# A three-layer graph attention kernel: W2 three chunks behind W1, and VectorE's work of a step in another order

## The chip, the cores and the metric

One core of one Trainium2 chip. The time is the device time of one launch in microseconds, the median of the runs shown. Beside it stands one execution that the profiler recorded. The engines are TensorE (PE in the rows, its weight loads PEld), VectorE (DVE), ScalarE (ACT), GpSimd (POOL) and SyncE (SP, which issues DMAs).

## The reference

64 graphs of 128 nodes with 256 features. The input is normalised and clipped at zero, three layers follow, and the input is added at the end. In numpy's words:

```python
x = relu(layernorm(x_in))
for l in range(3):
    si, sj = x @ attn_w[l, :256], x @ attn_w[l, 256:]
    s = leaky(si[:, :, None] + sj[:, None, :] + attn_b[l], 0.2)
    attn = softmax(where(adj + eye > 0, s, -inf))
    h = layernorm(x + attn @ x, g1[l], beta1[l])             # LN1
    ff = gelu(h @ W1[l] + b1[l]) @ W2[l] + b2[l]             # 256 -> 1024 -> 256
    x = layernorm(h + ff, g2[l], beta2[l])                   # LN2
out = x_in + x
```

All of it is float32. The two dense products keep their precision by splitting each operand into a high and a low part and adding three products (hi x hi, hi x lo, lo x hi).

## The kernel before

The 64 graphs are 16 groups (`ITEMS`) of 4 (`GPI`), so a group is 512 tokens. There are 3 x 16 = 48 steps, numbered 0 to 47 through the layers, and step n does the feed-forward part of group n. All x lives in SBUF (`xs`) from layer to layer. The program of each engine is written by hand: each has a `body(l, i, p)` for a step, run by `steps` (L196), which unrolls the first and the last steps of each layer and loops over those between, two at a time. The order of the instructions on an engine is the order of that code, and the engines meet at semaphores alone.

A step walks over the `KH` = 8 chunks of the hidden width, c = 0 to 7. For a chunk:

- TensorE, `w1` (L887): six products of 512 columns into one of two PSUM buffers `U`. It waits until the GELU of two chunks ago has read its buffer (`gelu_done`).
- ScalarE, `gelu` (L471): the GELU of `U` twice, once as float32 `G` (two buffers) and once as `Ghi` (four buffers).
- `split_g`: `Glo` = G - Ghi, on VectorE (L646), for chunks 0 and 7 on GpSimd (L359, `POOL_CHUNKS`). The GELU two chunks later waits for it, as it writes the same `G`.
- TensorE, `w2` (L904): twelve products of 256 columns into `F`, which collects the group's output. It waits for `Ghi` and `Glo` of its chunk. `LAG` says how many chunks W2 is behind W1; the last `LAG` chunks of a group are done in the next step.

Around these eight chunks a step carries the other stages of its neighbours, each placed behind some chunk c. For the next group, n + 1: the softmax weights are transposed (`transpose_e`, TensorE c = 0), copied by ScalarE, multiplied with x (`aggregate`, c = 1), and VectorE adds x (`residual`, L624) and takes LN1's statistics (`statistics1` L635, `aggregate1` L640). GpSimd makes the scale and the shift out of them in four small operations (`rstd1`, L327), ScalarE applies them (`normalise1`, L440), TensorE transposes the result (`transpose_h`, L880, behind chunk 5), and ScalarE writes h's parts out of PSUM (`affine_h`, L447), GpSimd its low part (`split_h`, L351). W1 of the next step reads those. `h_rows` (L656, chunk 7) makes h + b2 for the residual in two whole-group operations (L659 by g1, L661 the added rows); that of group n + 1 is at the end of step n. For n + 2: `scores` on VectorE (c = 0) and `exps` on ScalarE (L413, behind GELU(2)); they need another ScalarE table than the GELU, so a table is loaded ahead of them and another behind. For n + 3: `dots` (L543), eight products with a sum each, whose sj part goes to DRAM (`store_sj`) and comes back as a row for every partition (`load_sj`). For n - 1: `residual2` (L666) adds h to F once all its W2 chunks are done, then `statistics2`, `aggregate2`, `centre2` and `finish2` (L673 to L696) are LN2 and write x, with a square root by GpSimd between (`rstd`, L320). In layer 0 a step also takes in a new group (`statistics0`, `aggregate0`, `mask`, `scale_mask`, `minus_mean`, and ScalarE's `features`), in layer 2 GpSimd adds the input to the finished group (`output`, L374) ahead of its split of chunk 7.

The order on VectorE in a step is the code's L757 to L819; on ScalarE L499 to L531; on TensorE L941 to L952; on GpSimd L380 to L393.

## Time and profile before

| | us |
|---|---|
| median of 3 runs | 1390.94 (1390.1 to 1391.72) |
| the profiled execution | 1388.28 |
| its span | 1386.3 |
| busy: TensorE / VectorE / ScalarE / GpSimd | 1259.2 / 1258.3 / 990.4 / 552.8 |
| mean granted TensorE clock | 0.984 of full speed |

The span runs from the first to the last instruction that the profiler saw. A row of a timeline gives the start in the span, the time that it took, the engine, the line, the operation with output and inputs, how many were merged, and in brackets how long the engine stood idle ahead of it and what ended the wait. Spans of neighbouring instructions overlap a little, since the next one starts before the one ahead has drained.

### The profile page before, as it was taken

Reading aid. Unit: us, or ns where it says so; the run is one execution under the profiler, and the core shown is the slowest. Engines: PE = TensorE matmul, PEld = TensorE weight load, DVE = VectorE, ACT = ScalarE, POOL = GpSimd, SP = SyncE. Lnnn points to the kernel's source line nnn. Section 1 sums busy time; section 2 is a strip of 40 time slices with the busy share of each in tenths; the row PEclk is TensorE's granted clock in tenths of the full one; section 3 lists DMA queues with packets and bytes.
Section 4 is the critical chain, followed back from the end, with each engine's and each line's share of the span. In section 5 each row is a group of like instructions: output and inputs, shape, how many; then the busy total and the mean of one; then the engine's idle time right before and its main releaser. Section 6 shows DMA issues by size and latency. Waiting matters only on the chain.

```text
span 1386.3 us, 26643 instructions
## 1 busy us (share of the span) xinstructions
PE 1259.2 (91%) x7880; PEld 1116.0 (80%) x7880; DVE 1258.3 (91%) x3123; ACT 990.4 (71%) x1758; POOL 552.8 (40%) x541
## 2 busy tenths in 40 slices
PE   1799989998999989999999999998999998999997
PEld 1688878887888878888888888887888878888886
DVE  6899999999999999989998998999889898899877
ACT  3777887778777876776677677776766677666673
POOL 3353334333433343333234333333455344554453
PEclk9899999999999999999999999999999999999999
DMA  6211111011200012000000000000112111111102
GB/s 182 60 33 45 41 33 36 30 53 30 99 9 8 16 30 91 8 15 8 8 8 15 8 8 17 9 9 9 46 39 68 38 38 38 45 58 48 38 31 76
DMA packets 58474, 51.30 MB, mean 37 GB/s; under 512 B 13616, under 2 KB 51376, under 8 KB 58416
## 3 DMA queue, kind: packets, MB, share of 16 engines
q1 hardware_dynamic: 44880, 38.17, 8.9%
q10 hardware_dynamic: 13536, 12.42, 3.3%
q8 instruction: 29, 0.48, 0.1%
q14 instruction: 29, 0.24, 0.1%
HBM read 42.09 MB, written 8.48 MB: 36 GB/s over the span
## 4 chain that ended last, share of the span: by engine, by line
DVE 49%; issue 21%; PE 16%; ACT 10%; DVEq 3%; ACTq 1%; DMA 1%; POOL 0%; SPq 0%
DVE Glo L649 8%; PE F L925 8%; DVE junk L556 6%; DVE r L659 5%; PE U L900 5%; DVE st L638 4%; DVE st L676 4%; DVE t L604 3%; DVE F L670 3%; DVE t L611 2%; DVE ssc L592 2%; DVE r L631 2%; ACT Ghi L481 2%; ACT G L479 2%; ACT Hhi L454 2%
## 5 line engine op out<-in xcount | busy, mean ns | idle before, releaser
L925 PE MATMUL F<-W2hi,Ghi 128*128 128x256 f32 x1536 | 440.7, 287 | 64.6 <-DVE Glo L649 60.7
L479 ACT ACTIVATE G<-U,b1c 128x512 f32<-128x512 f32 x384 | 264.5, 689 | 312.5 <-PE U L900 299.6
L925 PE MATMUL F<-W2hi,Glo 128*128 128x256 f32 x1536 | 429.9, 280 | 0.0
L925 PE MATMUL F<-W2lo,Ghi 128*128 128x256 f32 x1536 | 429.8, 280 | 0.0
L925 PEld LDWEIGHTS F<-W2hi,Ghi 128*128 128x128 f32 x1536 | 290.1, 189 | 103.1 <-DVE Glo L649 69.3
L649 DVE TENSOR_TENSOR Glo<-G,Ghi 128x512 fp32r<-128x512 f32 x288 | 227.5, 790 | 82.3 <-ACT Ghi L481 70.8
L925 PEld LDWEIGHTS F<-W2lo,Ghi 128*128 128x128 f32 x1536 | 290.9, 189 | 11.6
L925 PEld LDWEIGHTS F<-W2hi,Glo 128*128 128x128 f32 x1536 | 291.2, 190 | 0.0
L900 PE MATMUL U<-Hhi,W1hi 128*128 128x512 f32 x768 | 259.5, 419 | 19.6 <-ACT Ghi L481 19.3
L481 ACT ACTIVATE Ghi<-U,b1c 128x512 fp32r<-128x512 f32 x384 | 263.1, 685 | 0.0
L900 PE MATMUL U<-Hhi,W1lo 128*128 128x512 f32 x768 | 240.5, 395 | 0.0
L900 PE MATMUL U<-Hlo,W1hi 128*128 128x512 f32 x768 | 239.9, 394 | 0.0
L331 POOL TENSOR_TENSOR ve<-mv,epsc 128x4 f32<-128x4 f32 x48 | 12.8, 268 | 460.3 <-DVE mv L643 460.3
L356 POOL TENSOR_TENSOR Hlo<-hT,Hhi 128x512 fp32r<-128x512 f32 x96 | 148.0, 1557 | 117.5 <-ACT Hhi L454 112.1
L361 POOL TENSOR_TENSOR Glo<-G,Ghi 128x512 fp32r<-128x512 f32 x96 | 171.5, 1790 | 52.1 <-ACT Ghi L481 52.0
L900 PEld LDWEIGHTS U<-Hhi,W1lo 128*128 128x128 f32 x768 | 145.6, 190 | 32.7
L900 PEld LDWEIGHTS U<-Hlo,W1hi 128*128 128x128 f32 x768 | 145.0, 189 | 32.8
L900 PEld LDWEIGHTS U<-Hhi,W1hi 128*128 128x128 f32 x768 | 122.0, 192 | 29.8 <-ACT Ghi L481 25.8
L556 DVE SCALAR_TENSOR_TENSOR junk<-xs,rows 128x256 bf16<-128x256 f32 x384 | 138.2, 425 | 0.8 <-DMA ab<-in_L_gnn_attn_b_dram 0.5
L444 ACT ACTIVATE r<-r,nmr,rs 128x256 f32<-128x256 f32 x192 | 99.5, 593 | 25.5 <-POOL nmr L336 25.3
L661 DVE TENSOR_TENSOR r<-r,rows 128x1024 f32<-128x1024 f32 x48 | 103.5, 2156 | 1.7
L419 ACT ACTIVATE e<-t,negm 128x128 f32<-128x128 f32 x192 | 98.5, 515 | 8.0 <-DVE negm L616 7.4
(67 smaller groups left out, 1814.2 us busy)
## 6 DMA issues: line engine op xcount, KB each, us to landing
xin<-in_x_dram SPq DMA_DIRECT2D x32, 512.0 KB, 3.8
t<-sj_dram ACTq DMA_DIRECT2D x46, 256.0 KB, 3.2
out_dram<-xs SPq DMA_DIRECT2D x15, 512.0 KB, 4.6
adjin<-in_adj_dram SPq DMA_DIRECT2D x16, 256.0 KB, 3.9
W1raw<-in_L_gnn_W_dram SPq DMA_DIRECT2D x3, 1024.0 KB, 8.3
W2raw<-in_L_gnn_W_dram SPq DMA_DIRECT2D x3, 1024.0 KB, 10.8
rows<-in_L_gnn_attn_w_dram SPq DMA_DIRECT2D x3, 256.0 KB, 5.0
rows<-in_L_gnn_g_dram SPq DMA_DIRECT2D x6, 128.0 KB, 4.8
```

What stands on the lines that cost most here:

```text
L356: nc.gpsimd.tensor_tensor(Hlo[p][:, k, :], hT[:, k, :], Hhi[p][:, k, :].bitcast(F32), ALU.subtract).then_inc(h_lo, 1)
L361: nc.gpsimd.tensor_tensor(Glo[c % 4][:, :], G[:, c % 2, :], Ghi[c % 4][:, :].bitcast(F32), ALU.subtract).then_inc(glo_pool, 1)
L419: nc.scalar.activation(e[:, q, :], t[:, :, q], ACT.Exp, bias=negm[:, q:q + 1], accum_out=den[:, q:q + 1]).then_inc(exp_done, 1)
L444: nc.scalar.activation(r[p][:, q, :], r[p][:, q, :], ACT.Identity, bias=nmr1[:, q:q + 1], scale=rs1[:, q:q + 1]).then_inc(n1_done, 1)
L479: nc.scalar.activation(G[:, c % 2, :], U[:, c % 2, :], ACT.Gelu, bias=b1c[:, l, c:c + 1]).then_inc(gelu_done, 1)
L481: nc.scalar.activation(Ghi[c % 4][:, :], U[:, c % 2, :], ACT.Gelu, bias=b1c[:, l, c:c + 1]).then_inc(gelu_done, 1)
L556: nc.vector.scalar_tensor_tensor(out=junk[:, k % 2, :], in0=xs[:, g, q, :], scalar=1.0, in1=row(l, a), op0=ALU.mult, op1=ALU.mult, accum_o ...
L649: nc.vector.tensor_tensor(Glo[c % 4][:, :], G[:, c % 2, :], Ghi[c % 4][:, :].bitcast(F32), ALU.subtract).then_inc(glo_ready, 1)
L659: nc.vector.tensor_tensor(r[p][:, :, :], r[p][:, :, :], row4(l, G1), ALU.mult).then_inc(hres_steps, 1)
L661: nc.vector.tensor_tensor(r[p][:, :, :], r[p][:, :, :], row4(l, CB), ALU.add).then_inc(hres_steps, 1)
L900: last = nc.tensor.matmul(U[:, c % 2, :], w[:, k, cols], h[:, k, :], start=(at_ == 0), stop=(at_ == len(pairs) - 1))
L925: last = nc.tensor.matmul(F[:, p, b, d0:d0 + D], g[:, toks], w[:, c, :], start=(c == 0 and q % PER == 0 and at_ == 0), stop=(c == KH - 1 a ...
```

## The change

`LAG` goes from 2 to 3: TensorE does W2 of chunk c behind W1 of chunk c + 3. On ScalarE `normalise1` moves from behind GELU(3) to behind GELU(4), and `store_sj` with the weights' parts from behind GELU(4) to behind GELU(5). On VectorE `dots` is cut in portions of its four graphs q (`qs`): two graphs behind chunk 1, one behind chunk 3, one behind chunk 4. `residual2` and `residual` move from chunk 1 to chunk 2, `statistics1` from chunk 1 and `aggregate1` from chunk 2 to chunk 3, `statistics2` from 2 to 4, `aggregate2` and `centre2` from 3 to 5, `finish2` from 4 to 6. The waits for `bn1` and `bn2` move with them.

```diff
-LAG = 2
+LAG = 3
...
-                    if c == 3:
+                    if c == 4:
                         if nxt is not None:
                             normalise1(nxt, 1 - p)
-                    if c == 4:
+                    if c == 5:
                         if last is not None:
                             store_sj(last, group(l, i, 3))
...
-            def dots(m, g, l):
+            def dots(m, g, l, qs=range(GPI)):
...
-                    if c == 2 and nxt is not None:
-                        dve.wait_ge(bn1, GPI * (nxt + 1))
-                    if c == 3 and prev is not None:
+                    if c == 5 and prev is not None:
                         dve.wait_ge(bn2, GPI * (prev + 1))
...
                     if c == 1:
+                        if last is not None:
+                            dots(last, group(l, i, 3), layer(l, i, 3), range(2))
+                    if c == 2:
                         if prev is not None:
                             residual2(prev, 1 - p)
                         if nxt is not None:
                             residual(nxt, group(l, i, 1), 1 - p)
+                        if last_of_layer(l, i):
+                            w1_lo(l + 1, 0, 2)
+                    if c == 3:
+                        if first_of_layer(l, i):
+                            w2_lo(l, 4, 5)
+                        if nxt is not None:
                             statistics1(nxt, 1 - p)
-                    if c == 2:
+                            dve.wait_ge(bn1, GPI * (nxt + 1))
+                        if last is not None:
+                            dots(last, group(l, i, 3), layer(l, i, 3), range(2, 3))
                         if nxt is not None:
                             aggregate1(nxt)
-                        if last_of_layer(l, i):
-                            w1_lo(l + 1, 0, 2)
-                        if first_of_layer(l, i):
-                            w2_lo(l, 4, 5)
+                    if c == 4:
                         if last is not None:
-                            dots(last, group(l, i, 3), layer(l, i, 3))
+                            dots(last, group(l, i, 3), layer(l, i, 3), range(3, GPI))
                         if prev is not None:
                             statistics2(prev, 1 - p)
-                    if c == 3 and prev is not None:
-                        aggregate2(prev)
-                        centre2(prev, group(l, i, -1), 1 - p, layer(l, i, -1))
-                    if c == 4:
-                        if prev is not None:
-                            finish2(prev, group(l, i, -1), layer(l, i, -1))
...
                     if c == 5:
+                        if prev is not None:
+                            aggregate2(prev)
+                            centre2(prev, group(l, i, -1), 1 - p, layer(l, i, -1))
...
+                    if c == 6:
+                        if prev is not None:
+                            finish2(prev, group(l, i, -1), layer(l, i, -1))
```

The order on VectorE in a step, from the split of chunk 1 (L649 is `split_g`, L670 `residual2`, L631 `residual`, L638 and L643 LN1's statistics and their aggregation, L556 the dots, L676 LN2's statistics; the line numbers are those of the kernel before). Before:

```order
L649 TENSOR_TENSOR Glo<-G,Ghi 128x512
L670 TENSOR_TENSOR F<-F,r 128x1024
L631 SCALAR_TENSOR_TENSOR r<-T,rden,xs 128x256 x4
L638 BN_STATS st<-r 128x6 x4
L649 TENSOR_TENSOR Glo<-G,Ghi 128x512
L643 BN_AGGR mv<-st 128x2 x4
L556 SCALAR_TENSOR_TENSOR junk,sij<-xs,rows 128x256 x8
L676 BN_STATS st<-F 128x6 x4
L649 TENSOR_TENSOR Glo<-G,Ghi 128x512
```

and with the change, from the same split:

```order
L649 TENSOR_TENSOR Glo<-G,Ghi 128x512
L556 SCALAR_TENSOR_TENSOR junk,sij<-xs,rows 128x256 x4
L649 TENSOR_TENSOR Glo<-G,Ghi 128x512
L670 TENSOR_TENSOR F<-F,r 128x1024
L631 SCALAR_TENSOR_TENSOR r<-T,rden,xs 128x256 x4
L649 TENSOR_TENSOR Glo<-G,Ghi 128x512
L638 BN_STATS st<-r 128x6 x4
L556 SCALAR_TENSOR_TENSOR junk,sij<-xs,rows 128x256 x2
L643 BN_AGGR mv<-st 128x2 x4
L649 TENSOR_TENSOR Glo<-G,Ghi 128x512
L556 SCALAR_TENSOR_TENSOR junk,sij<-xs,rows 128x256 x2
L676 BN_STATS st<-F 128x6 x4
```

The splits in the second list are those of chunks 1, 2, 3 and 4. LN1's statistics (L638) stood ahead of the split of chunk 2 and now stand behind that of chunk 3; their aggregation (L643) stood ahead of the split of chunk 3 and now stands behind it too.

The order on ScalarE from GELU(3) on (L479 and L481 are the two halves of a GELU, L444 `normalise1`, L426 `store_sj`, L454 `affine_h`):

```order
 L479 ACTIVATE G<-U,b1c 128x512
 L481 ACTIVATE Ghi<-U,b1c 128x512
-L444 ACTIVATE r<-r,nmr,rs 128x256 x4
-L479 ACTIVATE G<-U,b1c 128x512
-L481 ACTIVATE Ghi<-U,b1c 128x512
-L426 DMA sj_dram<-sij 128x4
-L479 ACTIVATE G<-U,b1c 128x512
-L481 ACTIVATE Ghi<-U,b1c 128x512
+L479 ACTIVATE G<-U,b1c 128x512
+L481 ACTIVATE Ghi<-U,b1c 128x512
+L444 ACTIVATE r<-r,nmr,rs 128x256 x4
+L479 ACTIVATE G<-U,b1c 128x512
+L481 ACTIVATE Ghi<-U,b1c 128x512
+L426 DMA sj_dram<-sij 128x4
```

`normalise1` moves behind GELU(4), and the small store behind GELU(5), right ahead of `affine_h`, which stays.

## Rows read from the trace of the kernel before

**Rows 1.** Windows: busy us (x instructions) of PE, PEld, DVE, ACT, POOL, clock; page's W2 group
```profile
644.00:671.00 27.00, 25.85 (x165) 22.95 (x164) 24.59 (x62) 19.82 (x36) 9.53 (x10) 1.00 0.03 10
...
L925 PE MATMUL F<-W2hi,Ghi 128*128 128x256 f32 x1536 | 440.7, 287 | 64.6 <-DVE Glo L649 60.7
```

**Rows 2.** Timeline of VectorE: h_rows' first operation for groups 1, 16, 32, 46
```profile
72.25 1.21 DVE L659 TENSOR_TENSOR r<-r,rows 128x1024 f32<-128x1024 f32 x1
...
486.82 2.32 DVE L659 TENSOR_TENSOR r<-r,rows 128x1024 f32<-128x1024 f32 x1
...
920.77 2.31 DVE L659 TENSOR_TENSOR r<-r,rows 128x1024 f32<-128x1024 f32 x1
...
1327.23 3.41 DVE L659 TENSOR_TENSOR r<-r,rows 128x1024 f32<-128x1024 f32 x1
```

**Rows 3.** Timeline of TensorE, step 22: W1(2), W1(5), W2(3), transposes of h, next W1(2)
```profile
660.20 0.82 PE L900 MATMUL U<-Hhi,W1hi 128*128 128x512 f32 x2
...
669.34 0.74 PE L900 MATMUL U<-Hhi,W1hi 128*128 128x512 f32 x2 [0.50 <-ACT Ghi L481]
...
671.71 0.39 PE L925 MATMUL F<-W2hi,Ghi 128*128 128x256 f32 x1 [0.70 <-DVE Glo L649]
...
673.21 1.04 PE L884 MATMUL T<-ident,r 128*128 128x128 f32 x8
...
687.17 0.82 PE L900 MATMUL U<-Hhi,W1hi 128*128 128x512 f32 x2
```

**Rows 4.** Timeline of ScalarE, same step: table load, Ghi(3), GELU(4), first affine_h
```profile
663.27 1.28 ACT L419 ACT_TABLE_LOAD   x1
...
668.61 0.68 ACT L481 ACTIVATE Ghi<-U,b1c 128x512 fp32r<-128x512 f32 x1
...
671.14 0.68 ACT L479 ACTIVATE G<-U,b1c 128x512 f32<-128x512 f32 x1
...
673.85 0.78 ACT L454 ACTIVATE hT<-T,be1c,g1c 128x512 f32<-128x512 f32 x1 [0.30 <-PE T L884]
```

**Rows 5.** Timeline of VectorE, same step
```profile
652.25 1.21 DVE L659 TENSOR_TENSOR r<-r,rows 128x1024 f32<-128x1024 f32 x1
...
655.62 0.17 DVE L621 RECIPROCAL rden<-den 128x4 f32<-128x4 f32 x1
...
660.48 0.68 DVE L649 TENSOR_TENSOR Glo<-G,Ghi 128x512 fp32r<-128x512 f32 x1
...
664.19 1.39 DVE L638 BATCH_NORM_STATS2 st<-r 128x6 f32<-128x256 f32 x4
...
665.73 0.69 DVE L649 TENSOR_TENSOR Glo<-G,Ghi 128x512 fp32r<-128x512 f32 x1
...
666.62 0.40 DVE L556 SCALAR_TENSOR_TENSOR junk<-xs,rows 128x256 bf16<-128x256 f32 x1
...
674.10 1.67 DVE L695 SCALAR_TENSOR_TENSOR xs<-xs,rs,rows 128x256 f32 x4
...
677.82 1.50 DVE L649 TENSOR_TENSOR Glo<-G,Ghi 128x512 fp32r<-128x512 f32 x1 [1.45 <-ACT Ghi L481]
```

**Rows 6.** Timeline of GpSimd, same step: first and last of LN1's four small operations
```profile
666.79 0.29 POOL L331 TENSOR_TENSOR ve<-mv,epsc 128x4 f32<-128x4 f32 x1 [9.85 <-DVE mv L643]
...
668.65 0.20 POOL L336 TENSOR_TENSOR nmr<-nm,rs 128x4 f32<-128x4 f32 x1
```

**Rows 7.** Timelines of VectorE and GpSimd, layer 2: h_rows' first operation, output addition
```profile
1036.59 3.42 DVE L659 TENSOR_TENSOR r<-r,rows 128x1024 f32<-128x1024 f32 x1
...
1036.07 2.85 POOL L378 TENSOR_TENSOR xs<-xs,xin 128x1024 f32 x1
```

**Rows 8.** Windows of layer 2, columns as in rows 1
```profile
1027.00:1030.40 3.40, 1.37 (x10) 1.37 (x11) 3.26 (x12) 3.40 (x8) 0.98 (x2) 0.96 0.02 1
1030.40:1033.30 2.90, 2.90 (x14) 2.80 (x13) 2.90 (x8) 1.85 (x4) 0.23 (x1) 0.50 0.00 0
1033.30:1037.00 3.70, 3.70 (x23) 3.23 (x23) 1.39 (x3) 2.64 (x5) 3.51 (x3) 0.97 0.29 71
```

More of the change, by code:

```diff
@@ L548, in dots @@
                     dve.wait_ge(s_rows2, 16 * 6)
-                for q in range(GPI):
+                for q in qs:
                     if l == 0:
@@ L808, in body @@
                             w2_lo(l, 5, KH)
-                    if c == 6 and new is not None:
-                        scale_mask(new)
+                    if c == 6:
+                        if prev is not None:
+                            finish2(prev, group(l, i, -1), layer(l, i, -1))
+                        if new is not None:
+                            scale_mask(new)
                     if c == KH - 1:
```

## The prediction

> **What bounds the kernel now.** I read the busy times of one stretch as long as a step first: of 27.00 us TensorE is busy 25.85 and VectorE 24.59, at full clock, while ScalarE has 7 us to spare [rows 1]. So no engine has much to give but ScalarE, and the question is which wait closes a step. The page's group of W2 products names one: 60.7 us in all behind VectorE's Glo [rows 1]. The starts of the first of the two row operations of h_rows (L659), one for each step, give the steps their lengths [rows 2]: 15 steps in 486.82 - 72.25 = 414.6 us (layer 0 but its first step), 16 in 434.0 (layer 1), 14 in 406.5 (layer 2 up to step 45). A step of layer 1 takes 27.0 us (W1(2) to W1(2), 660.20 to 687.17) [rows 3].
>
> Then the timeline of TensorE over one such step [rows 3]. The reader is to see two waits. W1 of chunk 5 (669.34) stands for ScalarE's GELU of chunk 3, and the W2 behind it (671.71, chunk 3 with a lag of two) stands for VectorE's low part Glo. From W1(5) to that W2 are 2.37 us, where a W1 without a wait takes about 1.4, so this wait costs 1.0 us a step. The first wait is ScalarE's doing: between the GELUs of chunks 2 and 3 it has the exponentials and two table loads, from 663.27, so that Ghi(3) ends at 668.61 + 0.68 = 669.29 [rows 4], and nothing on ScalarE can pull it forward, as GELU(2) stands ahead of the exponentials and needs W1(2). I count from the start of W1(2), 660.20: the exponentials start at 3.07, Ghi(3) ends at 9.09, the transposes of h (L884) start at 13.01, and the next W1(2) starts at 687.17, which is 13.96 behind the transposes.
>
> **What the change does to this.** *The lag.* W2(c) stands behind W1(c+3). At the place of the wait it is now W2(2), whose Glo is long there; the 1.0 us goes. The wait of W1(5) for Ghi(3) stays: the same three W1 and three W2 pieces lie between W1(2) and W1(5). The W2 work, 12 matrix products a chunk, is the same in all, so nothing else comes off TensorE.
>
> *The order on VectorE.* The expensive line is that statistics1 and aggregate1 of the next group, which stood ahead of split_g(2) and ahead of split_g(3), now both stand behind split_g(3). That split waits for Ghi(3), and Ghi(3) comes behind the exponentials, at 9.09. Until now GpSimd had LN1's sums at 666.79, that is 6.6, and its chain (666.79 to 668.85) [rows 6] ran beside the exponentials: it was hidden. Now it follows them. Laid out from the rows, with the duration that each piece has there:
>
> - Ghi(3) ends: 9.09.
> - split_g(3) and the four aggregations: 665.73 to 666.62 takes both, 0.89 [rows 5].
> - statistics1 with the drain behind it: 664.19 to 665.73, 1.54.
> - two dots at most 0.40 each [rows 5], 0.80.
> - GpSimd's four small operations and the hand-over: 668.85 - 666.79 = 2.06, and 0.1: 2.15 [rows 6].
> - normalise1: ScalarE from the end of Ghi(3), 669.29, to 671.14, and 0.1 to its own end [rows 4]: 2.0 with its start. GELU(4), now ahead of it, fits in the wait (1.2 us against 5 from Ghi(3) to GpSimd's last operation).
> - hand-over to TensorE: 0.1.
>
> That is 9.09 + 0.89 + 1.54 + 0.80 + 2.15 + 2.0 + 0.1 = 16.6 for the start of the transposes, in place of 13.0. What is behind them on TensorE (W1(6), the W2 pieces, W1(7), the next step's W1(0), W1(1), its two other T jobs) stays 13.96, and only then comes the W1(2) that starts the circle again. So it is a closed circle of 16.6 + 13.96 = **30.6 us a step**, through all four engines. TensorE reaches the transposes at 9.14 + 1.4 + 1.5 = 12.0 and idles for 4.6 us.
>
> *What else moves.* The dots (eight, in three portions) cost the same and fill the wait of VectorE. residual2 moves a chunk later, as the last W2 of the previous step does; it ends with residual by about 8, ahead of 9.09. store_sj moves behind GELU(5), load_sj stays behind affine_h some 2.7 us later, time for the 2 KB store to land. aggregate2, centre2 and finish2 move to chunks 5 and 6. This makes a second circle: exponentials to Ghi(3) 6.02; as above to the end of normalise1 7.4; GELU(5) 1.2 (half of 671.14 to 673.55, as 0.30 ahead of 673.85 is a wait); affine_h and GELU(6) from 673.85 to 677.82, 4.0 [rows 4, 5]; split_g(6), stretched beside GpSimd, 1.5; finish2 1.7; the row operations 652.25 to 655.62, 3.4; from the reciprocal to the maximum 655.62 to 660.48, 4.9 [rows 5]; and back to the exponentials. Sum 30.1, in layer 0 with the mask's work 30.4: just under the first. In layer 2 GpSimd's addition of the output lies beside the row operation and makes it 3.42 in place of 1.21 [rows 7]; finish2 now releases that output right ahead of the row operations, so the 2.2 us stay, and this circle gives **32.3** there. split_h on GpSimd is behind the rstd of the later LN2 now (some 0.9 us), which W1(0) does not yet feel.
>
> *The sum without the clock.* Layer 0: 15 x 30.6 - 414.6 = +44.4, and its first step +3.6. Layer 1: 16 x 30.6 - 434.0 = +55.6. Layer 2: 14 x 32.3 - 406.5 = +45.7. Step 46 has no exponentials: about +1.5. The tail: one more W2 chunk behind the last W1, the same work, 0 (bounds -1 and +1.4, a W2 piece). Together +151: 1539 for the profiled execution.
>
> *The clock.* A place in layer 2 shows what an idle TensorE costs: busy 1.37 of 3.40 us, then granted 0.50 (1.2 in place of 2.4 GHz) for the whole of 2.90 us of work, with traces of it on both sides [rows 8]. Lost: 0.5 x 2.90 + 0.04 x 3.40 + 0.03 x 3.70 = 1.7 us. In layer 1 idle stretches of about 0.7 and 1.0 us left the clock at 1.00 [rows 1]. 4.6 us of idle are more than at that place, so I expect a fall in each step, and all that it costs lies on the first circle, on the transposes and what follows. The bounds are 0 and 1.7 a step. I take 1.5, near the row, a little less because part of the slow stretch may pass in the idle time. Layers 0 and 1: 32 x 1.5 = +48; layer 2 has 32.3 from the other circle already (30.6 + 1.5 = 32.1): 0.
>
> Sum: 1388.3 + 151 + 48 = 1587. The profiled execution is 2.7 below the median of the runs, so **1590**.
>
> **Rivals.**
>
> *The clock holds* (chance 0.20). The row shows a fall after shorter idle, but with two idle stretches close together; one long one might pass. Then 1539 + 2.7, about 1542.
>
> *VectorE's row operations are slowed in every layer* (0.12). The first of them takes 1.21 in layer 1 and 3.42 beside GpSimd's output in layer 2 [rows 5, 7]. In the changed step GpSimd starts split_h later and the chunk-7 Glo later, so both may cover the first row operation. Then the second circle is 30.1 + 2.2 = 32.3 in all layers, and with the clock's falls, which it partly covers, the time is 1590 to 1625. The Trainium skill ("GPSIMD Engine Reference", Specifications) says that GpSimd shares its SBUF interfaces with VectorE, with contention for instructions with two SBUF inputs. Both row operations are of that kind, so by that rule they would be slow in all layers and the step 32.3 us. The trace agrees as far as those two rows go; nothing yet shows GpSimd beside the first operation in layers 0 and 1, so I leave it a rival.
>
> *It gets faster* (0.04). One mechanism: ScalarE works through the exponentials early enough that Ghi(3) comes before VectorE needs it; then LN1's statistics are still in time and only the 1.0 us of the W2 wait is left to count. It decides at one point: the transposes must be ready at 12.0, and my layout has 16.6. The exponentials with their table loads, 663.27 to 0.6 ahead of 668.61, are about these 4.6 us. So it would need nearly all of them to run before W1(2), which the order on ScalarE does not allow. If it did: 1388.3 - 47 x 1.0 + 2.7 = 1344.
>
> *The lag matters and the late statistics do not show* (0.01), since some other wait lets both cancel: 1391.
>
> **Numbers.** Forecast (circle through the late statistics, with the clock): 0.63, own range 1565 to 1615. 0.2% is about what a measurement of this kernel can tell from no change. Slower 0.95, same 0.01, faster 0.04. The range 1532 to 1625 holds the forecast, the clock that holds and most of the second rival.
>
> **What would show it.** In the changed profile: ScalarE's normalise1 waits about 4 us for GpSimd behind GELU(4) (before: hardly); TensorE's transposes L884 wait for ScalarE some 4.6 us in each of 46 steps, and the 60.7 us of W2 behind Glo [rows 1] are mostly gone; VectorE idles about 1 us or more ahead of split_g(3); the L659 starts lie 30.6 to 32.5 apart; the granted clock is 0.94 to 0.97 over nearly every step. Wrong would be: steps of 26 to 27 us, or LN1's aggregation done before the exponentials end.

## The result, and the profile after

The changed kernel takes 1643.31 us (median of 4 runs, 1641.02 to 1644.63) beside 1390.52 for the kernel before: 1.1816 times as long, 95% interval 1.1796 to 1.1837. The forecast had the direction and the mechanism, with 1590 us in a range of 1532 to 1625; the time lies 53 us above the forecast and 18 above the range.

The page of the changed kernel, its first lines, the granted clock in 40 slices, and four groups:

```profile
span 1639.1 us, 26681 instructions
...
PE 1346.8 (82%) x7880; PEld 1201.9 (73%) x7880; DVE 1246.4 (76%) x3123; ACT 996.7 (61%) x1758; POOL 541.4 (33%) x541
...
PEclk8899889998999899988999899989998999989998
...
L649 DVE TENSOR_TENSOR Glo<-G,Ghi 128x512 fp32r<-128x512 f32 x288 | 212.7, 739 | 333.3 <-ACT Ghi L481 333.1
...
L931 PE MATMUL F<-W2hi,Ghi 128*128 128x256 f32 x1536 | 442.7, 288 | 2.4 <-POOL Glo L361 2.4
...
L890 PE MATMUL T<-ident,r 128*128 128x128 f32 x384 | 93.2, 423 | 227.6 <-ACT r L444 227.6
...
L444 ACT ACTIVATE r<-r,nmr,rs 128x256 f32<-128x256 f32 x192 | 99.5, 589 | 219.0 <-POOL nmr L336 219.0
```

Beside [rows 1]: the wait of W2 for VectorE's Glo is gone (2.4 us in all, on GpSimd), as the lag was to bring. In its place TensorE stands 227.6 us at the transposes of h for ScalarE, ScalarE 219.0 us at normalise1 for GpSimd's `nmr`, and VectorE 333.1 us at its splits for the GELU. The clock is 0.909 in place of 0.984.

One step of layer 1, as in [rows 3 to 6]. TensorE: W1(2), W1(5), the transposes of h, the next W1(2):

```profile
850.63 0.58 PE L906 MATMUL U<-Hhi,W1hi 128*128 128x512 f32 x1
...
859.76 0.50 PE L906 MATMUL U<-Hhi,W1hi 128*128 128x512 f32 x1 [0.49 <-ACT Ghi L481]
...
867.65 0.69 PE L890 MATMUL T<-ident,r 128*128 128x128 f32 x2 [4.83 <-ACT r L444]
...
884.22 0.58 PE L906 MATMUL U<-Hhi,W1hi 128*128 128x512 f32 x1
```

ScalarE: table load of the exponentials, Ghi(3), the first normalise1 with its wait, the first affine_h:

```profile
853.69 1.28 ACT L419 ACT_TABLE_LOAD   x1
...
859.02 0.68 ACT L481 ACTIVATE Ghi<-U,b1c 128x512 fp32r<-128x512 f32 x1
...
865.53 0.60 ACT L444 ACTIVATE r<-r,nmr,rs 128x256 f32<-128x256 f32 x1 [4.66 <-POOL nmr L336]
...
868.80 0.78 ACT L454 ACTIVATE hT<-T,be1c,g1c 128x512 f32<-128x512 f32 x1
```

VectorE: residual, split_g(3), statistics1, the dots behind it, aggregate1, centre2:

```profile
855.86 1.66 DVE L631 SCALAR_TENSOR_TENSOR r<-T,rden,xs 128x256 f32<-128x256 f32 x4 [0.32 <-DVE F L670]
...
859.74 0.69 DVE L649 TENSOR_TENSOR Glo<-G,Ghi 128x512 fp32r<-128x512 f32 x1 [2.22 <-ACT Ghi L481]
...
860.35 1.40 DVE L638 BATCH_NORM_STATS2 st<-r 128x6 f32<-128x256 f32 x4
...
862.02 0.43 DVE L556 SCALAR_TENSOR_TENSOR junk<-xs,rows 128x256 bf16<-128x256 f32 x1 [0.28 <-DVE st L638]
...
862.72 0.38 DVE L643 BATCH_NORM_AGGREGATE mv<-st 128x2 f32<-128x6 f32 x4
...
869.74 1.66 DVE L687 SCALAR_TENSOR_TENSOR xs<-F,mv,rows 128x256 f32 x4
```

GpSimd: the first and the last of LN1's four small operations:

```profile
863.17 0.55 POOL L331 TENSOR_TENSOR ve<-mv,epsc 128x4 f32<-128x4 f32 x1 [15.82 <-DVE mv L643]
...
865.29 0.20 POOL L336 TENSOR_TENSOR nmr<-nm,rs 128x4 f32<-128x4 f32 x1
```

The circle of the forecast can be read off. W1(2) starts at 850.63. Ghi(3) ends at 859.02 + 0.68 = 859.70, 9.07 later (9.09 before). VectorE has stood ready since the end of residual (857.52) and waits 2.22 us for it. split_g(3) runs from 859.74, the statistics from 860.35, the dots from 862.02, the aggregation from 862.72 to 863.10, GpSimd from 863.17 to 865.49, normalise1 from 865.53, the transposes from 867.65: 17.02 behind W1(2), where they were at 13.01.

The lengths of the steps, VectorE's first row operation for groups 1, 16, 32 and 46, as in [rows 2]:

```profile
76.70 1.22 DVE L659 TENSOR_TENSOR r<-r,rows 128x1024 f32<-128x1024 f32 x1
...
576.62 1.22 DVE L659 TENSOR_TENSOR r<-r,rows 128x1024 f32<-128x1024 f32 x1
...
1108.08 1.21 DVE L659 TENSOR_TENSOR r<-r,rows 128x1024 f32<-128x1024 f32 x1
...
1571.76 1.22 DVE L659 TENSOR_TENSOR r<-r,rows 128x1024 f32<-128x1024 f32 x1
```

Layer 0 without its first step takes 499.9 us (414.6 before), layer 1 531.5 (434.0), steps 32 to 45 463.7 (406.5). That is +85, +97 and +57; step 0 adds 4.5, step 46 5.6 and the tail 2.6, together 252.8, the difference of the spans.

TensorE's timeline, taken apart at W1(2) and at the transposes, means in us:

| steps | kernel | W1(2) to transposes | transposes to next W1(2) | step |
|---|---|---|---|---|
| 1 to 15 | before | 13.27 | 14.42 | 27.70 |
| | changed | 16.98 | 16.22 | 33.20 |
| 16 to 31 | before | 13.16 | 13.96 | 27.13 |
| | changed | 17.02 | 16.23 | 33.25 |
| 32 to 45 | before | 14.49 | 14.51 | 29.00 |
| | changed | 17.00 | 16.17 | 33.17 |

The column up to the transposes is the circle's new part. The one behind them should have stayed at 13.96 by the forecast, but for the clock. It grew by 2.3 us in layer 1, and windows of the same step say why (columns as in [rows 1]):

```profile
862.00:866.40 4.40, 0.82 (x7) 0.62 (x6) 3.67 (x17) 0.87 (x2) 2.16 (x4) 0.99 0.00 0
866.40:872.90 6.50, 5.25 (x19) 4.67 (x20) 2.62 (x9) 5.73 (x11) 2.98 (x4) 0.50 0.13 41
872.90:878.00 5.10, 5.10 (x33) 4.61 (x33) 4.37 (x7) 1.93 (x4) 1.80 (x2) 0.98 0.00 0
```

TensorE stands idle for 4.83 us, the clock falls to 0.50 (1.2 in place of 2.4 GHz) while it still stands, and then stays there for 6.5 us, 5.25 of them with work: 2.6 us lost. In the place that the forecast went by the slow stretch was 2.90 us long [rows 8].

### The profile page after: what moved, and what is told of

It reads as the page before. It is cut to its first block, busy times and chain, and to the rows that moved or that the text cites. A ratio compares the mean times of both kernels' runs of the same rounds, so it can differ in the third digit from the quotient of the medians.

```text
span 1639.1 us, 26681 instructions
## 1 busy us (share of the span) xinstructions
PE 1346.8 (82%) x7880; PEld 1201.9 (73%) x7880; DVE 1246.4 (76%) x3123; ACT 996.7 (61%) x1758; POOL 541.4 (33%) x541
## 4 chain that ended last, share of the span: by engine, by line
PE 38%; issue 29%; ACT 13%; POOL 10%; DVE 7%; ACTq 1%; DMA 1%; DVEq 0%; POOLq 0%; SPq 0%
PE U L906 17%; PE F L931 12%; PE T L890 4%; PE T L881 3%; ACT e L419 3%; POOL rs L334 3%; ACT r L444 3%; DVE st L638 3%; ACT Ghi L481 2%; POOL Glo L361 2%; ACT L479 2%; ACT L419 1%; POOL Hlo L356 1%; DVE junk L556 1%; POOL ve L331 1%
## 5 line engine op out<-in xcount | busy, mean ns | idle before, releaser
L479 ACT ACTIVATE G<-U,b1c 128x512 f32<-128x512 f32 x384 | 263.8, 687 | 379.0 <-PE U L906 351.0
L649 DVE TENSOR_TENSOR Glo<-G,Ghi 128x512 fp32r<-128x512 f32 x288 | 212.7, 739 | 333.3 <-ACT Ghi L481 333.1
L931 PEld LDWEIGHTS F<-W2hi,Ghi 128*128 128x128 f32 x1536 | 300.8, 196 | 18.8 <-issue 3.0
L931 PEld LDWEIGHTS F<-W2lo,Ghi 128*128 128x128 f32 x1536 | 299.6, 195 | 16.2
L906 PE MATMUL U<-Hhi,W1hi 128*128 128x512 f32 x768 | 281.1, 450 | 25.9 <-ACT Ghi L481 25.6
L890 PE MATMUL T<-ident,r 128*128 128x128 f32 x384 | 93.2, 423 | 227.6 <-ACT r L444 227.6
L481 ACT ACTIVATE Ghi<-U,b1c 128x512 fp32r<-128x512 f32 x384 | 261.8, 682 | 0.0
L331 POOL TENSOR_TENSOR ve<-mv,epsc 128x4 f32<-128x4 f32 x48 | 24.9, 518 | 703.7 <-DVE mv L643 703.7
L906 PE MATMUL U<-Hhi,W1lo 128*128 128x512 f32 x768 | 256.2, 417 | 0.0
L906 PE MATMUL U<-Hlo,W1hi 128*128 128x512 f32 x768 | 254.6, 415 | 0.0
L890 PEld LDWEIGHTS T<-ident,r 128*128 128x128 f32 x384 | 74.1, 221 | 237.4 <-ACT r L444 237.4
L444 ACT ACTIVATE r<-r,nmr,rs 128x256 f32<-128x256 f32 x192 | 99.5, 589 | 219.0 <-POOL nmr L336 219.0
L906 PEld LDWEIGHTS U<-Hhi,W1lo 128*128 128x128 f32 x768 | 157.6, 205 | 37.5
L556 DVE SCALAR_TENSOR_TENSOR junk<-xs,rows 128x256 bf16<-128x256 f32 x384 | 144.8, 424 | 10.5 <-DVE st L638 9.5
L356 POOL TENSOR_TENSOR Hlo<-hT,Hhi 128x512 fp32r<-128x512 f32 x96 | 129.9, 1374 | 5.6 <-ACT Hhi L454 5.5
```

The lines of the kernel that those rows point to most:

```text
L356: nc.gpsimd.tensor_tensor(Hlo[p][:, k, :], hT[:, k, :], Hhi[p][:, k, :].bitcast(F32), ALU.subtract).then_inc(h_lo, 1)
L444: nc.scalar.activation(r[p][:, q, :], r[p][:, q, :], ACT.Identity, bias=nmr1[:, q:q + 1], scale=rs1[:, q:q + 1]).then_inc(n1_done, 1)
L479: nc.scalar.activation(G[:, c % 2, :], U[:, c % 2, :], ACT.Gelu, bias=b1c[:, l, c:c + 1]).then_inc(gelu_done, 1)
L481: nc.scalar.activation(Ghi[c % 4][:, :], U[:, c % 2, :], ACT.Gelu, bias=b1c[:, l, c:c + 1]).then_inc(gelu_done, 1)
L556: nc.vector.scalar_tensor_tensor(out=junk[:, k % 2, :], in0=xs[:, g, q, :], scalar=1.0, in1=row(l, a), op0=ALU.mult, op1=ALU.mult, accum_o ...
L649: nc.vector.tensor_tensor(Glo[c % 4][:, :], G[:, c % 2, :], Ghi[c % 4][:, :].bitcast(F32), ALU.subtract).then_inc(glo_ready, 1)
```

## Experiments

All ratios are to the kernel before on the same chip. First the attribution, in four kernels.

**The lag alone** (`lag_only`).

```diff
-LAG = 2
+LAG = 3
```

> The kernel before with LAG = 3 alone. Theory (the late LN1 statistics make the new circle of 17.0 + 16.2 us, the lag is innocent): about the time of before, 1380 to 1405; residual2 on VectorE now waits for a W2 that ends 3.0 us behind W1(2) in place of 0.9, and that wait goes straight into LN1 (ready some 2 us later, still ahead of 12.0 plus a little), so steps of layer 1 at 27.0 to 27.4 us. Rival (the lag itself costs, through residual2 and the later W2 chunks): over 1450, with LN1's aggregation late although it stands where it stood.

Measured: 1416.03 us, ratio 1.019 (1.0173 to 1.0207). In most steps of layer 1 the transposes are 13.2 behind W1(2) and the step is 27.5 us long. So the lag is not what costs 250 us, but it took 26, more than the theory said. Groups of the whole execution show where. finish2 (L695) in the kernel before:

```profile
L695 DVE SCALAR_TENSOR_TENSOR xs<-xs,rs,rows 128x256 f32 (+1 forms) x188 | 78.4, 481 | 0.0
```

and with the lag of three W2, finish2 and the transposes:

```profile
L925 PE MATMUL F<-W2hi,Ghi 128*128 128x256 f32 x1536 | 434.5, 283 | 3.1 <-DVE W2lo L708 1.6
...
L695 DVE SCALAR_TENSOR_TENSOR xs<-xs,rs,rows 128x256 f32 (+1 forms) x188 | 134.5, 776 | 0.0
...
L884 PE MATMUL T<-ident,r 128*128 128x128 f32 x384 | 59.0, 303 | 67.5 <-ACT r L444 67.5
```

TensorE's wait has changed its place. W2 stands for 3.1 us in all, where it stood 60.7 us for VectorE's Glo [rows 1], and the transposes stand 67.5 us for ScalarE's normalise1, 7.0 in the kernel before. One step of layer 1 (W1(2) at 678.26) shows the way: residual2 waits 0.88 us for the last W2 of the group before, normalise1 1.97 us for GpSimd, the transposes 1.01 us. From the first transpose to W1(6) are 1.15 us, in place of 0.79, since TensorE now takes the four graphs as ScalarE brings them. So the lag makes LN1 late through residual2, as the rival said, but by little.

The 188 instructions of finish2 take 134.5 us in place of 78.4. They are not what the 26 us are: finish2_behind_split5, below, slows them more and costs 7 us, and in the step above TensorE waits for nothing behind the transposes.

**The late statistics alone** (`ln1_late_only`): the kernel before, lag two.

```diff
                     if c == 1:
...
-                            statistics1(nxt, 1 - p)
                     if c == 2:
-                        if nxt is not None:
-                            aggregate1(nxt)
...
-                            dots(last, group(l, i, 3), layer(l, i, 3))
+                            dots(last, group(l, i, 3), layer(l, i, 3), range(3))
...
+                    if c == 3:
+                        if nxt is not None:
+                            statistics1(nxt, 1 - p)
+                            dve.wait_ge(bn1, GPI * (nxt + 1))
+                        if last is not None:
+                            dots(last, group(l, i, 3), layer(l, i, 3), range(3, GPI))
+                        if nxt is not None:
+                            aggregate1(nxt)
```

> The kernel before, LAG = 2, with statistics1 and aggregate1 behind split_g(3) and one of the four dots between them, nothing else moved. Theory: nearly the whole loss comes back, 1600 to 1650, transposes of h 17.0 us behind W1(2), granted clock near 0.91. Rival (the lag or the other moves carry a good part): 1400 to 1550.

Measured: 1606.15 us, 1.1554 (1.1535 to 1.1574). This move (with it the dots of one graph go in between) brings 216 of the 253 us. The page shows the same three waits:

```profile
L649 DVE TENSOR_TENSOR Glo<-G,Ghi 128x512 fp32r<-128x512 f32 x288 | 207.4, 720 | 301.3 <-ACT Ghi L481 299.1
...
L887 PE MATMUL T<-ident,r 128*128 128x128 f32 x384 | 91.9, 418 | 203.8 <-ACT r L444 203.8
...
L444 ACT ACTIVATE r<-r,nmr,rs 128x256 f32<-128x256 f32 x192 | 99.5, 588 | 250.3 <-POOL nmr L336 250.3
```

**The changed kernel with the statistics early** (`ln1_early_in_after`).

```diff
                     if c == 1:
-                            dots(last, group(l, i, 3), layer(l, i, 3), range(2))
+                            dots(last, group(l, i, 3), layer(l, i, 3), range(1))
                     if c == 2:
...
                             residual(nxt, group(l, i, 1), 1 - p)
+                            statistics1(nxt, 1 - p)
+                            dve.wait_ge(bn1, GPI * (nxt + 1))
+                        if last is not None:
+                            dots(last, group(l, i, 3), layer(l, i, 3), range(1, 2))
+                        if nxt is not None:
+                            aggregate1(nxt)
                     if c == 3:
...
-                            statistics1(nxt, 1 - p)
-                            dve.wait_ge(bn1, GPI * (nxt + 1))
...
-                            aggregate1(nxt)
```

> The changed kernel with statistics1 and aggregate1 back ahead of split_g(3), one of the dots between them, all else as changed. Theory: the transposes come at about 13.0 again (residual2 3.7, residual, statistics, aggregation, 8.9; GpSimd 11.1; normalise1 13.1), steps of about 27.0 in layer 1, no fall of the clock: 1350 to 1400. Rival (the other moves, of normalise1 behind GELU(4) and LN2 to chunks 4 to 6, cost too): above 1430.

Measured: 1487.65 us, 1.0707 (1.0689 to 1.0725). That is outside the theory's range and in the rival's: 156 of the 253 us come back, 97 stay with the other moves. The 216 and the 97 are more than the 253 together, so the two do not simply add. VectorE (split_g(2), residual2, statistics1, aggregate1) of a step whose W1(2) starts at 761.97:

```profile
765.47 0.69 DVE L649 TENSOR_TENSOR Glo<-G,Ghi 128x512 fp32r<-128x512 f32 x1
...
766.08 1.22 DVE L670 TENSOR_TENSOR F<-F,r 128x1024 f32<-128x1024 f32 x1
...
769.20 1.40 DVE L638 BATCH_NORM_STATS2 st<-r 128x6 f32<-128x256 f32 x4
...
771.57 0.37 DVE L643 BATCH_NORM_AGGREGATE mv<-st 128x2 f32<-128x6 f32 x4
```

and ScalarE's normalise1:

```profile
774.59 0.60 ACT L444 ACTIVATE r<-r,nmr,rs 128x256 f32<-128x256 f32 x1 [2.40 <-POOL nmr L336]
```

residual2 and residual stand behind split_g(2) now, as the lag and the change put them. So LN1's aggregation ends at 771.94, 9.97 behind W1(2), and the transposes come at 14.75. The expectation had 13.0: it put residual2 at 3.7 where it starts at 4.1, gave 5.2 us from there to the end of the aggregation where 5.9 were needed, and 2.2 us for GpSimd's operations and the hand-over where they took 2.7. LN1 a chunk later costs even where no GELU is waited for.

**The changed kernel, lag two** (`changed_lag_two`): `LAG = 2`, all else as changed.

> The changed kernel with LAG = 2 again. Theory (the loss is the order on VectorE alone): W2 is not what the transposes wait for, so they stay 17.0 us behind W1(2) and the time stays at 1630 to 1650. Rival (a later W2 carries part of it): below 1610, by the 26 us that the lag alone cost in the kernel before or more.

Measured: 1656.35 us, 1.1909 (1.1885 to 1.1932), in layer 1 17.02 and 16.23 us, as in the changed kernel. Taking the lag back gives nothing. Of the 13 us more 9 lie in layer 2, where the part behind the transposes is 16.85 in place of 16.17; TensorE's waits for GpSimd's Glo are 9.4 us in all, 2.4 in the changed kernel.

Then the two terms of the sum.

**TensorE kept busy** (`warm_in_after`): the changed kernel with products that nothing uses, so it does more work.

```diff
+            def keep_busy(n, p):
+                pe.wait_ge(r_done, GPI * (n + 1))
+                for _ in range(20):
+                    nc.tensor.matmul(T[:, 0, :], Hhi[p][:, 0, 0:P], Hhi[p][:, 0, :], start=True, stop=True)
...
                     if c == 5 and nxt is not None:
+                        keep_busy(nxt, p)
                         transpose_h(nxt, 1 - p)
```

> The changed kernel with 20 idle products of 512 columns on TensorE (about 4.6 us at full clock) ahead of the transposes of h, in a PSUM bank that the transposes then overwrite; they add work and wait only for residual. Theory (2.2 us of each step are the clock's, the circle itself is 31.0): the granted clock stays at 1.00 and the steps are 31.0 us, 1643 - 47 x 2.2 = about 1540. Rival (the clock is a by-product and something else sets the 33.2 us): 1640 or more, as the filler adds work.

Measured: 1554.73 us, 1.1185 (1.1166 to 1.1203). W1(2), the transposes and the next W1(2):

```profile
740.69 0.58 PE L911 MATMUL U<-Hhi,W1hi 128*128 128x512 f32 x1
...
757.71 0.98 PE L895 MATMUL T<-ident,r 128*128 128x128 f32 x7 [0.32 <-ACT r L444]
...
771.74 0.58 PE L911 MATMUL U<-Hhi,W1hi 128*128 128x512 f32 x1
```

and the windows of the two parts of this step:

```profile
740.70:757.70 17.00, 16.22 (x94) 13.84 (x92) 13.29 (x41) 10.51 (x21) 2.17 (x4) 1.00 0.00 0
757.70:771.70 14.00, 13.99 (x91) 12.77 (x92) 11.38 (x21) 9.21 (x15) 7.03 (x6) 1.00 0.07 19
```

17.02 and 14.03: in this step the first part is the same to 0.01 us, the second is what it was before the change but for 0.07, and the clock is at 1.00. The expectation of 1540 was 15 too low, the rival is out. 4.7 us of useless work in each step make the kernel 89 us faster. That splits the loss: 1554.7 - 1390.3 = 164 us for the circle, 1643.3 - 1554.7 = 89 for the clock. Behind the transposes the 45 steps give back 98 us (16.2 to 14.0). Some 9 of them go into a longer first part, 17.51 in place of 17.00 in layer 2 and 17.12 in place of 17.02 in layer 1.

**Half of it** (`ten_in_after`): `range(10)`.

> The changed kernel with 10 idle products on TensorE (2.3 us) ahead of the transposes in place of the 20 that kept the clock up: 2.6 us stay idle. Theory (the loss by the clock grows with the idle stretch): from W1(2) to the transposes 17.0 as before, from the transposes to the next W1(2) between 14.0 and 16.2, about 15; 1580 to 1620. Rival (some work in the stretch is enough to keep the clock): 1555 as with 20. Second rival (any stretch over 2 us costs the full 2.2 us): 1643.

Measured: 1572.45 us, 1.1305 (1.1273 to 1.1337). One step with a fall, W1(2) to transposes and transposes to the next W1(2):

```profile
718.70:735.80 17.10, 13.99 (x84) 12.02 (x82) 13.28 (x41) 10.51 (x21) 2.07 (x4) 1.00 0.00 0
735.80:751.40 15.60, 15.58 (x92) 14.14 (x93) 12.89 (x24) 9.20 (x15) 7.36 (x6) 0.89 0.06 17
```

With 2.3 to 2.6 us idle in every step, six of the 16 steps of layer 1 had such a fall, at 1.3 to 1.6 us each; the other ten took 14.0 behind the transposes. So both rivals are out: the loss is neither gone nor full, a shorter idle stretch makes falls rarer and shorter. The theory had about 15 us in each step and 1580 to 1620; the mean is 14.6, and the time lies 8 us below its range.

**A longer link** (`one_more_dot_in_link`).

```diff
                     if c == 3:
...
-                            dots(last, group(l, i, 3), layer(l, i, 3), range(2, 3))
+                            dots(last, group(l, i, 3), layer(l, i, 3), range(2, GPI))
                         if nxt is not None:
                             aggregate1(nxt)
                     if c == 4:
-                        if last is not None:
-                            dots(last, group(l, i, 3), layer(l, i, 3), range(3, GPI))
```

> The changed kernel with the dots of graph 3 moved into the gap between LN1's statistics and its aggregation, beside those of graph 2: two instructions, 0.70 us, are moved from behind the aggregation to ahead of it, no work is added. Theory (everything between split_g(3) and the aggregation lies on the closed circle): transposes at 17.7 in place of 17.0, every step 0.7 longer or a little more with the clock, 1643 + 46 x 0.7 = about 1675. Rival (VectorE has 8 us of idle time a step, so 0.7 more ahead of the aggregation is hidden): 1640 to 1648.

Measured: 1680.08 us, 1.2079 (1.2053 to 1.2105). Statistics, first dot and aggregation in a step of it:

```profile
711.92 1.40 DVE L638 BATCH_NORM_STATS2 st<-r 128x6 f32<-128x256 f32 x4
...
713.60 0.43 DVE L556 SCALAR_TENSOR_TENSOR junk<-xs,rows 128x256 bf16<-128x256 f32 x1 [0.28 <-DVE st L638]
...
714.99 0.37 DVE L643 BATCH_NORM_AGGREGATE mv<-st 128x2 f32<-128x6 f32 x4
```

VectorE idles for some 9 us in a step of layer 1 of the changed kernel, and still 0.70 us of its own work put ahead of the aggregation makes it 37 us slower. The gap from statistics to aggregation grows from 2.37 (860.35 to 862.72) to 3.07. The transposes move by 0.44 and not by 0.70, mainly because GpSimd's four operations take 1.97 us here, where no dot runs beside them, in place of 2.32. The part behind the transposes adds the rest (16.68 in place of 16.23).

**The exponentials out of the way** (`exps_behind_gelu3`).

```diff
-                    if c == 2 and far is not None:
+                    if c == 3 and far is not None:
                         exps(far)
```

> The changed kernel with the exponentials on ScalarE behind GELU(3) in place of GELU(2). Theory (the statistics are late because they stand behind a split that waits for a GELU behind the exponentials): Ghi(3) ends some 4.7 us sooner, VectorE goes straight from residual (ends near 7.5) into split_g(3), the transposes come at 14.8 in place of 17.0, steps near 30: 1480 to 1530. Rival (the exponentials, 4.7 us of ScalarE, cost the same wherever they stand): 1630 or more.

Measured: 1516.31 us, 1.0907 (1.0874 to 1.094); in layer 1 transposes at 14.8 and steps of 30.0 in the mean. The same work on ScalarE one GELU later gives half of the loss back. So the order, split behind GELU behind exponentials, made LN1 late by half of the loss. The other half is there without it: VectorE goes into split_g(3) with no wait, straight from residual, and the transposes still come 1.7 us later than before.

Last, whether the profile pointed to something faster, and what slowed finish2.

**LN2 alone a chunk later** (`ln2_one_later`), the kernel before otherwise.

```diff
-                    if c == 3 and prev is not None:
+                    if c == 4 and prev is not None:
                         dve.wait_ge(bn2, GPI * (prev + 1))
...
-                        if prev is not None:
-                            statistics2(prev, 1 - p)
-                    if c == 3 and prev is not None:
-                        aggregate2(prev)
-                        centre2(prev, group(l, i, -1), 1 - p, layer(l, i, -1))
+                    if c == 3:
+                        if prev is not None:
+                            statistics2(prev, 1 - p)
                     if c == 4:
                         if prev is not None:
-                            finish2(prev, group(l, i, -1), layer(l, i, -1))
+                            aggregate2(prev)
+                            centre2(prev, group(l, i, -1), 1 - p, layer(l, i, -1))
...
                     if c == 5:
+                        if prev is not None:
+                            finish2(prev, group(l, i, -1), layer(l, i, -1))
```

> The kernel before, LAG = 2, LN1 untouched, with LN2 alone one chunk later: statistics2 behind split_g(3), aggregate2 and centre2 behind split_g(4), finish2 behind split_g(5). Theory: split_g(3) comes 1.4 us sooner, so the wait of W2(3) for it (1.0 us a step in layer 1) goes and the transposes come at 12.0 in place of 13.0: steps of about 26.0 in layer 1, 1 to 1.4 less in layer 2, layer 0 is full on VectorE and stays: 1350 to 1370. Rival (later LN2 delays split_g(6), h_rows and the scores as in the changed kernel): 1390 or more.

Measured: 1416.86 us, 1.0182 (1.0165 to 1.0199). The transposes did come at 12.4 in most steps of layer 1, and then the gain was lost. VectorE's finish2:

```profile
665.26 4.80 DVE L695 SCALAR_TENSOR_TENSOR xs<-xs,rs,rows 128x256 f32 x4
```

and GpSimd's split_h of the same step:

```profile
664.68 3.26 POOL L356 TENSOR_TENSOR Hlo<-hT,Hhi 128x512 fp32r<-128x512 f32 x2 [0.19 <-ACT Hhi L454]
```

finish2 takes 4.80 us here, 1.67 in the kernel before [rows 5]. Three of its four products take 1.52 us each. The third, at 668.14, takes 0.47: it stands in the gap between the end of split_h (667.94) and GpSimd's next operation, Glo of chunk 7 (668.33). Behind finish2 split_g(6) is late, and the next GELU(0) waits 2.45 us for it.

**finish2 alone behind split_g(5)** (`finish2_behind_split5`).

```diff
                     if c == 4:
-                        if prev is not None:
-                            finish2(prev, group(l, i, -1), layer(l, i, -1))
...
                     if c == 5:
+                        if prev is not None:
+                            finish2(prev, group(l, i, -1), layer(l, i, -1))
```

> The kernel before with one move: finish2 behind split_g(5) in place of split_g(4). Theory (VectorE's products of two SBUF operands are slowed while GpSimd computes Hlo; seen in ln2_one_later, 4.80 us for finish2 in place of 1.67): finish2 at 4 to 5 us again, h_rows and the scores later by 1.5 to 3 us a step, 1410 to 1480. Rival (the 4.80 us had to do with the other moves there): finish2 1.67 us and 1385 to 1395, as VectorE waits 1.5 us for GELU(6) behind it anyway.

Measured: 1397.58 us, 1.0057 (1.0041 to 1.0073), between the ranges of the two. The slowing is there by one move:

```profile
L695 DVE SCALAR_TENSOR_TENSOR xs<-xs,rs,rows 128x256 f32 (+1 forms) x188 | 143.3, 823 | 0.0
```

143.3 us in place of 78.4. But the time grows by 7 us alone. By layers, the mean step is 28.55 us in layer 0 (27.70 before), 26.83 in layer 1 (27.13) and 28.87 in layer 2 (29.00). So the cost is in layer 0, and the other two layers gain a little.

**Dots behind split_g(3)**, two of four graphs (`two_dots_behind_split3`) or one (`one_dot_behind_split3`), in the kernel before; here the edit with one.

```diff
-                            dots(last, group(l, i, 3), layer(l, i, 3))
+                            dots(last, group(l, i, 3), layer(l, i, 3), range(3))
                         if prev is not None:
                             statistics2(prev, 1 - p)
+                    if c == 3 and last is not None:
+                        dots(last, group(l, i, 3), layer(l, i, 3), range(3, GPI))
```

> The kernel before, LAG = 2, with the dots of graphs 2 and 3 behind split_g(3) in place of ahead of it; LN2 stays. Theory: split_g(3) comes 1.4 us sooner and the 1.0 us wait of W2(3) goes, LN2's finish stays ahead of most of split_h: 1350 to 1385. Rival (split_h comes 1 us sooner too and falls on finish2, which grows by as much): 1388 to 1420.

> The same with the dots of graph 3 alone: split_g(3) 0.7 us sooner. Theory: 0.7 us of the wait go, 1360 to 1388. Rival as above: 1388 to 1405.

Measured: with two 1390.38 us, 1.0004 (0.9994 to 1.0013), no difference; with one **1384.44 us, 0.9955 (0.9942 to 0.9968)**, the fastest version here. In most steps of layer 1 the transposes come at 12.0 to 12.3 in both. But the part behind them grows from 13.96 to 15.1, with two in eleven steps in a row, with one in every second step (26.0 and 27.4 us by turns). In both finish2 is slower again (112.8 and 106.4 us in all), as the rival said, and one row shows what it costs, W2(5) with two dots:

```profile
680.88 0.39 PE L927 MATMUL F<-W2hi,Ghi 128*128 128x256 f32 x1 [0.89 <-DVE Glo L649]
```

The last product of finish2 takes 1.52 us beside split_h, split_g(5) behind it 1.77, and W2(5) waits for that. The wait of W2(3) was not removed but moved: W2 stands for VectorE's Glo 65.8 us in all with two dots and 64.6 with one, 60.7 before. With one dot less is lost than won.

## Why the prediction was wrong

*The direction and the mechanism were right.* Ghi(3) at 9.07 (forecast 9.09), VectorE idle ahead of split_g(3) (2.22 us, "about 1 us or more"), ScalarE waiting for GpSimd behind GELU(4) (4.66, "about 4"), TensorE waiting at the transposes (4.83, "some 4.6"), the W2 wait gone. ln1_late_only shows that the one move named as the expensive line is enough; changed_lag_two, one_more_dot_in_link and exps_behind_gelu3 show that the circle goes the way it was drawn: the lag is no part of it, a longer link makes it longer, and so does what stands ahead of it.

*The step that failed is the size of the clock's term.* The forecast took 1.5 us a step for layers 0 and 1, called 1.7 the upper bound, and 0 for layer 2. Measured are 2.2 us a step: 16.2 behind the transposes, and 14.02 with TensorE kept busy. The bound came from one place with about 2 us of idle. It took for granted that a longer idle stretch is followed by a slow stretch as long as that one, part of it without work. In the step of the changed kernel shown above it is 6.5 us long and 5.25 of them are work. For 31 steps that is 0.7 too little each, 22 us. (The idle stretches of layer 1 that left the clock alone are 0.50 and 0.70 us [rows 3], not 0.7 and 1.0; the sum does not use them.)

*The circle was 0.4 too short.* 17.02 in place of 16.6. The statistics with their drain took 1.67 us, not 1.54, since a dot has to wait for the whole (0.28 us of idle); GpSimd's four operations 2.32 in place of 2.06. split_g(3) and the aggregations took 1.03 with their hand-over in place of 0.89, the two dots 0.70 in place of 0.80. Over the 31 steps of layers 0 and 1 that is some 13 us.

*Layer 2 was bound by the first circle, not by the second.* The forecast had 32.3 us there, through a first row operation of 3.42 us beside GpSimd's output. Its two row operations in layer 2 now:

```profile
1340.02 1.22 DVE L659 TENSOR_TENSOR r<-r,rows 128x1024 f32<-128x1024 f32 x1
...
1341.27 3.30 DVE L661 TENSOR_TENSOR r<-r,rows 128x1024 f32<-128x1024 f32 x1
```

Together 4.5 us in place of 5.6, so the second circle is near 31.2 by the forecast's own sum and does not bind; the clock then counts there too. 463.7 / 14 = 33.1 in place of 32.3, 12 us. Step 46 (+5.6, forecast 1.5) also waited at the transposes, 2.0 us, and the tail took 2.6 more, 7 us for the two. The 22, 13, 12 and 7 are the 54 us between the sum of 1587 and the profiled 1641.

*The rivals.* The clock did not hold. In layers 0 and 1 the first row operation was not slowed (1.22), and the second took mostly 2.2 as before. The Trainium skill ("GPSIMD Engine Reference", Specifications) names contention of GpSimd with VectorE's instructions of two SBUF inputs. That was right in kind and placed wrongly by me. In the changed kernel it was the second row operation of layer 2 (3.30 in place of 2.20), in the experiments finish2 (1.52 in place of 0.48 for one product). It does not take every such instruction: finish2 of the changed kernel takes 79.3 us in all, and the dots 0.42 us each beside GpSimd's operations on 128x4. "Faster" needed the exponentials out of the way; exps_behind_gelu3 moves them and is still 9% slower than before, with residual a chunk later. That residual2 and residual stand a chunk later cost nothing in the changed kernel, as the forecast said (residual ends 6.89 behind W1(2), ahead of 9.09). It shows once the late statistics are gone: ln1_early_in_after puts it at up to 97 us, together with the other moves and their clock.

Open: what makes the steps of layer 2 longer in changed_lag_two, why finish2 behind split_g(5) costs time in layer 0 alone, and how the 97 us of ln1_early_in_after divide among residual, normalise1 behind GELU(4) and LN2's later place, none of which was moved alone in the changed kernel.

## What to carry to other kernels

Where engines run in order and wait for each other, draw the closed circle through all of them for each order, and ask of a moved instruction what the instruction ahead of it waits for; VectorE had idle time, and that did not help what stood behind its wait. A slack of one chunk for one consumer (W2) was bought with the lateness of a longer chain (LN1 to the transposes): in lag_only TensorE's wait of some 60 us only moved from the one to the other. Where TensorE comes to wait each turn, price the clock by a stretch as long as the new wait, not by the nearest row; if none exists, the upper bound is that all work up to the next wait runs at the lower clock.

## What was not expected of the hardware

- After 4.83 us without work TensorE's clock was at 0.50 for 6.5 us. The loss was not the same in each step: in steps 22 to 25 it went 1.5, 2.1, 2.6, 2.8 us (transposes to next W1(2): 15.46, 16.08, 16.57, 16.77) and began again at 15.29. After 2.3 to 2.6 us of idle (ten_in_after) the clock fell in six of 16 steps of layer 1, for 1.3 to 1.6 us.
- Twenty useless products in a wait made the kernel 1643.3 - 1554.7 = 89 us faster.
- VectorE's products of two SBUF operands (128x256, float32) beside GpSimd's subtraction of 128x512: 4.80 us for four, in place of 1.67. The kernel before had all 188 products of finish2 between 475 and 487 ns, since its order just misses split_h. With the lag of three there, or with finish2, LN2 or the dots moved there, they took 106 to 168 us in all in place of 78.4.
- The other way round, GpSimd's four operations on 128x4 took 1.71 us in a step of exps_behind_gelu3 with nothing of VectorE beside the first two, 1.97 beside a split (one_more_dot_in_link), 2.06 beside dots [rows 6], and 2.32 to 2.54 beside a split and dots.
